# Layer 1 a whole batch behind layer 0, network 0 in the head bank, residuals in rotating buffers

**Trace summary.** The page is one execution under the profiler, slowest core; times in us unless marked ns, Lnnn a source line. Parts: engine busy times, 40 slices in busy tenths (PEclk is TensorE's granted clock), DMA queues, the critical chain, the costliest instruction groups (busy, mean ns, idle before and its releaser), DMA issues.

```text
span 3551.3 us, 54939 instructions
## 1 busy us (share of the span) xinstructions
PE 3004.4 (85%) x20144; PEld 1444.1 (41%) x20144; DVE 2481.0 (70%) x4573; ACT 2564.8 (72%) x5722; POOL 900.7 (25%) x685
## 2 busy tenths in 40 slices
PE   4667898988989798998989898898979889897787
PEld 2333343534444353444434343444435344443243
DVE  2465877868587786858688686868778686866524
ACT  2455787868787786868778686877778687876655
POOL 1131322313132231313232231313233131323100
PEclk7889999999999999999999999999999999998999
DMA  2001001010101101010100101010010101010210
GB/s 77 1 1 45 22 19 55 15 60 17 58 14 41 33 15 60 19 55 19 53 22 15 59 14 55 19 56 18 28 47 15 60 19 53 19 53 10 68 54 21
DMA packets 113449, 122.78 MB, mean 35 GB/s; under 512 B 13427, under 2 KB 86685, under 8 KB 113181
## 3 DMA queue, kind: packets, MB, share of 16 engines
q1 hardware_dynamic: 113180, 119.26, 10.5%
HBM read 64.70 MB, written 54.53 MB: 34 GB/s over the span
## 4 chain that ended last, share of the span: by engine, by line
PE 51%; DVE 22%; ACT 18%; issue 5%; POOL 3%; SPq 1%; DMA 0%; ACTq 0%; DVEq 0%; POOLq 0%
PE pb L611 21%; PE o_bank L611 12%; PE s L611 7%; PE e L611 6%; DVE nmax L1340 5%; ACT ex L1063 3%; PE e L704 3%; DVE stat L1266 2%; PE pb L732 2%; DVE side L1202 2%; DVE scratch L1278 1%; POOL scratch L1443 1%; ACT mlp_h L1020 1%; ACT scratch L996 1%; DVE stat L1237 1%
## 5 line engine op out<-in xcount | busy, mean ns | idle before, releaser
L1340 DVE TENSOR_REDUCE nmax<-s 128x1 f32<-128x512 f32 x1024 | 689.4, 684 | 339.6 <-PE s L611 331.4
L1063 ACT ACTIVATE ex<-s,nmax 128x512 f32<-128x512 f32 x1024 | 700.3, 686 | 188.1 <-DVE nmax L1340 176.0
L611 PE MATMUL o_bank<-ex,vsc 128*64 128x512 f32 x2048 | 514.7, 630 | 14.4 <-POOL vsc L1477 12.2
L611 PE MATMUL s<-qs,ks 96*128 96x512 bf16 x1024 | 390.0, 405 | 148.2 <-ACT ex L1063 137.5
L611 PE MATMUL e<-wqkv,hsh 128*128 128x512 f32 x768 | 457.6, 680 | 51.2 <-ACT scratch L963 31.6
L1477 POOL TENSOR_TENSOR vsc<-vrow,rinv 128x256 f32<-128x256 f32 x256 | 163.6, 639 | 1133.8 <-DVE rinv L1351 1128.7
L1438 POOL TENSOR_TENSOR scratch<-scratch 128x1024 f32<-128x1024 f32 x128 | 301.3, 2354 | 586.5 <-DVE scratch L1247 418.7
L1443 POOL TENSOR_TENSOR scratch<-scratch,stat 128x1024 f32<-128x1024 f32 x128 | 243.9, 1905 | 403.9 <-DVE stat L1259 403.9
L996 ACT ACTIVATE scratch<-pb,stat 128x128 f32<-128x128 f32 x1024 | 292.5, 376 | 56.0 <-DVE stat L1266 56.0
L611 PEld LDWEIGHTS s<-qs,ks 96*128 96x128 bf16 x1024 | 98.7, 99 | 456.5 <-ACT ex L1063 294.4
L611 PE MATMUL pb<-vb,scratch 128*64 128x65 f32 (+1 forms) x2176 | 193.1, 233 | 93.0 <-DVE scratch L1278 58.7
(11 more groups left out here) (196 smaller groups left out, 5707.6 us busy)
## 6 DMA issues: line engine op xcount, KB each, us to landing
parts_store<-side SPq DMA_DIRECT2D x64, 384.0 KB, 2.6
qs<-parts_store SPq DMA_DIRECT2D x128, 192.0 KB, 2.7
ks<-parts_store SPq DMA_DIRECT2D x128, 192.0 KB, 3.2
parts_store<-side SPq DMA_DIRECT2D x64, 256.0 KB, 2.9
parts_store<-side SPq DMA_DIRECT2D x64, 128.0 KB, 2.7
xin<-in_L_attn_x SPq DMA_DIRECT2D x16, 256.0 KB, 3.6
out<-o1T SPq DMA_DIRECT2D x16, 256.0 KB, 3.9
wqkv<-in_L_ffn_wqkv SPq DMA_DIRECT2D x1, 1536.0 KB
```

The source lines that it names most:

```text
L611: return pe.matmul(o, l, r, start=start, stop=stop, skip_group_check=True)
L1063: A(ex[:, w % 2, j, :], s_bank[c % 2][:], ACT.Exp, bias=nmax[:, c % 8:c % 8 + 1], accum_out=rsum[:, w % 2, j:j + 1]).then_inc(GA, 1)
L1340: V.tensor_reduce(nmax[:, c % 8:c % 8 + 1], s_bank[c % 2][:], X, ALU.max, negate=True).then_inc(GV, 1)
```

**Timings so far.**

| what | value |
|---|---|
| time, median of 3 | 3555.42 us |
| profiled execution, its own time | 3553.1 us |
| profiled execution, span of the trace | 3551.3 us |
| TensorE busy (share of the span) | 3004.4 us (85%) |
| ScalarE busy | 2564.8 us (72%) |
| VectorE busy | 2481.0 us (70%) |
| GpSimd busy | 900.7 us (25%) |
| mean granted TensorE clock | 0.940 |
| chain that ended last: TensorE, VectorE, ScalarE, issue | 51%, 22%, 18%, 5% |

**Task.**

```python
xn = layernorm(x)
s = min_gru(xn)                       # gates from xn @ W1, a scan over 512 tokens, then @ W2
for l in range(2):                    # two layers of local attention and a gated network
    h = shift_token(y)                # y starts as xn; half of the features come from the token before
    q, k, v = split(h @ wqkv[l])      # 8 heads of 64
    q, k = rotary(l2norm(q) * qs[l], l2norm(k) * ks[l])
    y = y + local_attention(q, k, v) @ wo[l]          # windows of 64 tokens
    h = layernorm(shift_token(y)) * lg[l] + lb[l]
    a, g = split(h @ w1[l] + b1[l])
    y = y + (a * gelu(g)) @ w2[l] + b2[l]             # "network l"
x = x + s * silu(y)
xn = layernorm(x)
s = attention(xn)                     # 16 heads, all 512 tokens; softmax over the query axis
x = x + s * silu(moe(xn))             # tokens routed to 8 experts; the other outputs are the bias alone
```

**Patch.** The turns are shifted: in turn i, layer 0 works on batch i and its projection, scores and heads come first in their lanes, layer 1's projection, scores and heads on batch i-1 come behind them, network 1 works on batch i-2 and the first norm on batch i+1. The 16-head attention moves from batches i-1 and i-2 to i-2 and i-3, and 8 of its 16 heads (2 before) belong to the earlier turn. The filling phase has four turns instead of two, and the emptying phase four.

Network 0 no longer takes banks a, b and c in rotation but only c, the bank of the heads, in the lane of the heads. It has centred rows of its own, `cent0`, and keeps its squares and inverse roots in rows of `mlp_h`. The residuals `x2`, `x3` rotate over two buffers and the input rows over three; the two copies on GpSimd (`keep0`, `keep1`) are gone. The sine products of the rotation go straight to `l_q`, so VectorE, not GpSimd, waits for the transposes of the tile before. `before(l, b)` names the layer and the batch that come before in a lane. All strings of `ORDER` are new.

```diff
-FIRST = 2
+FIRST, MIXED = 8, 6
...
+def before(l, b):
+    if l:
+        return (0, b + 1) if b < B - 1 else (1, b - 1)
+    return (1, b - 2) if b > 1 else (0, b - 1)
...
-        "p": lane("qkv1", -1, STEPS["qkv1"]) + lane("qkv0", 0, STEPS["qkv0"]),
-        "q": lane("attn1", -1, STEPS["attn1"]) + lane("attn0", 0, STEPS["attn0"]),
-        "r": lane("head1", -1, STEPS["head1"]) + lane("head0", 0, STEPS["head0"]) + lane("post0", 0, STEPS["post0"]),
-        "s": lane("pre", 0, STEPS["pre"]) + lane("gru", -1, STEPS["gru"]) + lane("post1", -1, STEPS["post1"])
-        + lane("keep0", 0, [("x0",)]),
-        "g": lane("glob", -2, second) + lane("glob", -1, values + first),
-        "v": lane("mix", -2, STEPS["mix"]) + lane("keep1", -1, [("x1",)]),
+        "p": lane("qkv0", 0, STEPS["qkv0"]) + lane("qkv1", -1, STEPS["qkv1"]),
+        "q": lane("attn0", 0, STEPS["attn0"]) + lane("attn1", -1, STEPS["attn1"]),
+        "r": lane("head0", 0, STEPS["head0"]) + lane("post0", 0, STEPS["post0"]) + lane("head1", -1, STEPS["head1"]),
+        "s": lane("post1", -2, STEPS["post1"]) + lane("gru", -1, STEPS["gru"]) + lane("pre", 1, STEPS["pre"]),
+        "g": lane("glob", -3, second) + lane("glob", -2, values + first),
+        "v": lane("mix", -3, rest) + lane("mix", -2, mixed),
...
-    turns = {"first": (0, 1), "middle": (i,), "last": (B, B + 1)}[phase]
+    turns = {"first": (-1, 0, 1, 2), "middle": (i,), "last": (B - 1, B, B + 1, B + 2)}[phase]
...
+        xs = [sb(f"x_{n}", [P, N])[:] for n in range(3)]
+        x2s, x3s = ([sb(f"{n}_{k}", [P, N])[:] for k in ("even", "odd")] for n in ("x2", "x3"))
...
+        norm0, norm1 = (cent0[:], mlp_h[:, 1, :], mlp_h[:, 0, :]), (cent[:], sq[:], rstd[:])
...
-                dst = post0_bank(s) if f is post[0] else bank_d
+                dst = bank_c if f is post[0] else bank_d
...
-                        if l == 0:
-                            need(pe, qkv[1], "act", b - 1, ("tk", NT - 1), "t")
+                        prior_l, prior_b = before(l, b)
+                        need(pe, qkv[prior_l], "act", prior_b, ("tk", NT - 1), "t")
...
-                        elif l == 0:
-                            need(pe, head[1], "dve", b - 1, ("wo", NT - 1), "x")
+                        elif l and b < B - 1:
+                            need(pe, post[0], "dve", b + 1, ("y",), "x")
+                        elif l or b > 1:
+                            need(pe, head[1], "dve", b - 1 if l else b - 2, ("wo", NT - 1), "x")
+                        else:
+                            need(pe, post[0], "dve", b - 1, ("y",), "x")
...
-                    o = l_s.rearrange("p (k h d) -> p k h d", k=2, d=DH)
+                    o = l_q.rearrange("p (k h d) -> p k h d", k=2, d=DH)
+                    if t:
+                        need(dve, f, "pe", b, ("tk", t - 1), "t")
...
-                    G.tensor_tensor(l_q, l_c, l_s, ALU.add).then_inc(f.sem["pool"], 1)
+                    G.tensor_tensor(l_q, l_c, l_q, ALU.add).then_inc(f.sem["pool"], 1)
...
-            def keep0_does(b, s):
...
-            def keep1_does(b, s):
```

More of the change, by code:

```diff
@@ L144, in mix_steps @@
             s += [("o", w // 2)]
-    return s + [("proj",), ("gate",), ("store",)]
+    n = MIXED // 2 * 5
+    return s[:n], s[n:] + [("proj",), ("gate",), ("store",)]
 def expert_steps():
@@ L291 @@
-        "pool": ("s11psps3psps8p2sv"),
+        "pe": ("4s2psps3ps3pspqpsqsprpqpqprp2rqpqpq3r4pspsrqp2qprprq2rspsqpsprp2rp2rqprps2prp2rqrp2rpqrqrq2rpqrpqrpr"
+               "pq2pr2qprp2rqrpqprqrp2rqprprqpr2pq2p3r2p3rqrprp2rqpqrprprqrpqrqrprprqrprpqpqprpqrpqprpqprpsqrpqrpqrs"
+               "qrprprqpspsrpr2sqpsrpspsqrpqprprq3rpsrpsrpq3pqspsqs3r2prsgr2gr2srgsgsgprgrqp2gr2qsgrgsgrq2grqv2g2rgq"
+               "gs2gv2grsqgsgv2gsq2gv2grgrgv2gr2gvgrgrgrgr"),
+        "act": ("5s2p3s10p3q3pq3pqprs2qpspqpsprpq3p3qs3pq2sr2qpsps3pqprprsprprp2s2prq3r2p3q2p3qrpq2pqp2q2pqprpqp2qrpq"
+                "2pqprp2qprqprpr3prp2rpr2pqp2qpqprqp2qrq4pqrp2q2pq3pqp2qrpq4p3q2pq2psrq2s2q2prpspqsp2s3pqp2qpr2pq2spr"
+                "psqr2s2pq2pqp2rspsq2sqrp2rspr2sgs2g2p2gps2gp2sr2qgqgq2g2qg2s2gsrgq3gs2gqgsgvgqgsq2g2s2gv3gqgr6gr2gv"),
@@ L297 @@
[L297 to L301, removed]
+        "pe": ("2gpvpgsgpvs2gp2gpvpsgspspqsgpgpsgpvqgspgqprgpqps2gprvqvq2gsrgprpqgsgrqrgprvpgrspgqgsrpqvrqgpgsrqsgpg"
+               "2rpgrpvgsrgpgprpqpspv3gsp2gqpvqpgqp2gprgsgprpgqg2rv2grvs2gsrpgpr2gvr2grv2gsgrgsvrqgsrqgsrgqrgvgrqgrg"
+               "qr2gvrq2rgqg4r2gr"),
@@ new lines @@
+        "act": ("p2gpgsgp2s2p2gv2gpspsgps2psp2gpqpg2qpgpq2pgpvgqsgsg3qgr2pspgpgq2sgvqpgrqgpgspsqgspsqgv2qs2gqrps2pgps"
+                "gsgpgpr4pgp3gqgpvqpgs2qg2psgp2gpgrp2rq2gpsrgprvr2grgpgpgs2g2sv4gs2qgsqvgsrgqsgsg2q2gqr2gq2g2qrq2gr2g"
+                "v"),
+        "dve": ("p2v2gsgsg2pgv3g2s2pvgpq2g2s2p2gps2gqrv2s2grsvpsp2gspgrqvpg2r2g2sgprsgsrvgsqrs2gpspr2gvrgspsprgspsrvq"
+                "2p3spvsrq2g2pgrgprgrsgsv2gsps2gsvsrgr2gsvr2g2s2grv2g2rsgqgvrgrs2grs2gvq2g3r2g3r2gr"),
+        "pool": ("2vpv2pv2p2vs3p2vpv2pvp2s2pv2ps2vs3v"),
@@ L309 @@
[L309 to L312, removed]
+        "pe": ("2gsvsg2pspsgsvsgpspgspsg2pgpqp2gvpqv2gpqgprgpqp2g2rp2gvgrgqgpvpqgsgqgsgrpvrpqpspgsvgqprsprgqgrpgprgs"
+               "grvpqgprpgqsprvprgqvpspgprsgpgrp2gr3gpgrqgpvgsqgrg2rqvrsgrsgrvgr2gpqrpgr2grprpqgvgpqv2grsr2g2rqvgq2g"
+               "rp2gv2gprgqgpgvgrvpgqgpr2pgrqpgrqrvpqpr2gqpqgsgpgsprvs2gs2ps4gvs2gvqsrg2s2gqgvp2gs2grsrv2gsps2gv2gqs"
+               "gvsvsqrvgsrqsqgrq2rgsr3gqrgr2gsr2gsrgr2gr3gv2gsgvgs2gsgv2gv2gs2gs2gsgvsvs2gs2gs2gv2gv2gs2gsgv4gsgv4g"
+               "sgvgv2gs4gvgs2g4xgvxg2x2g4xgvgx3gv4x2g3x2gxvg2x2g2xgxgxgxgvgxgvgv3xgxgxgxgxgx2gv4xgxg2x2gv2gxgv2gv4x"
+               "gxgxgx2gx2gv4x2g3x2gvgxv2g2x2g2x2gv2gx2gv3gv6gv3gv4g4v"),
@@ new lines @@
+        "act": ("sg2sgpgp2s2p2spgpgpgv4p2gqp2g2qpgpgpq2p2gvp2gsrs2gq2gpqpq2pgqgs2gv2spqpgqpsq2spsgrq2pgvpgsp2gpqsrgpg"
+                "qpsq3pgqgvsqg4pgrpgpgs4grg2p2rg2qgvg2pqrsrsg2r2gqv2gsp2gqpgqrp2gspqs4gqsrvgp2q4g2p2gvq2gp3gpgqrpq2pq"
+                "p2gpqgvprgqp2q2pqgp2gsp2sgqpvgs2gs2ps4gsvg2qp2gsgsgqgp2gsr2s2gvsgsg2s4gpsvg3s2qv2qgqrsg2qsgs2gr4gq3g"
+                "rgs2g2s4gsv2gs2g2s3gv2gs2gsg2s4gv2gs2gs3gvgsg2s5gs2gv3gsg2s4gv2gs2g2s3gsx3gv4gx3gv2gx8gvgx6gvgx7gv2g"
+                "x5gv2gx6gvgx6gv5gx2gx4gv7gv2g2v"),
@@ new lines @@
+        "dve": ("vsgpvs2g2s2psgs2gs3p2gvsqgvg2p2gp2gqrgrgvsgpsvgps3gvp2gsrpgqrgp2srv2sgsgs2pr2gqsrgvprp2gsprsvrp2sqpr"
+                "p3s2r2pv2gr2gpr2grsv2g3sprsvgrsqsgrgr2grgpr2gsvsgvgsr2grqr2gv2pgr2gvr4grv3g2pvgqp2grgrvprpgqp2grsgs2"
+                "gvqp2spr2gpv4gvg2srsp2g2s2gsvgs2gs2gv2s2g2sgvg2s2gvq4svrsrsr2sqrs2r3sr2gsr2gsrs3grgsv2g2sgv2gsvgs2gv"
+                "gs2gs3gv4gv2s2gs2g2sgvgsvs4gsv3gs2gsgv4gsgvgsvs2gs4gv2gsgsgsvgxs2gv2g4xgv4xgv5g2xg2xvgv6g4xgv2gv4g4x"
+                "gv2gv5g2xg2xgv4gv2g4xgv4gv2g4xv3gx2gv2gx2gx2gv2gv3gv4g2v"),
@@ L313 @@
+        "pool": ("2v3p2v2p2vps2p2vpv2pv2pspsp2vpsvs2vp3v2pv2pvp2v2pvs3v3svs7vs24v"),
     },
@@ L371, in build @@
         flows = {name: Flow(name, sem) for name in STEPS}
-        pre, gru, glob, mix, keep0, keep1, expert = (
-            flows[n] for n in ("pre", "gru", "glob", "mix", "keep0", "keep1", "expert"))
+        pre, gru, glob, mix, expert = (flows[n] for n in ("pre", "gru", "glob", "mix", "expert"))
         qkv = flows["qkv0"], flows["qkv1"]
@@ L420, in build @@
         stat = sb("stat", [P, 112])
-        scratch = sb("scratch", [P, 7168])
+        scratch = sb("scratch", [P, 6144])
         sc = lambda at, n: scratch[:, at:at + n]
-        l_qk, l_c, l_s, l_q = (sc(1024 * i, 1024) for i in range(4))
+        l_qk, l_c, l_q = (sc(1024 * i, 1024) for i in range(3))
         l_sq = l_c
-        prob = [sc(4096 + 512 * i, 512).rearrange("p (h n) -> p h n", n=P) for i in range(2)]
-        probT = [sc(5120 + 512 * i, 512).rearrange("p (h n) -> p h n", n=P) for i in range(2)]
-        o_row, oT = sc(6144, INNER), sc(6656, INNER).rearrange("p (r n) -> p r n", r=PAIRS)
+        prob = [sc(3072 + 512 * i, 512).rearrange("p (h n) -> p h n", n=P) for i in range(2)]
+        probT = [sc(4096 + 512 * i, 512).rearrange("p (h n) -> p h n", n=P) for i in range(2)]
+        o_row, oT = sc(5120, INNER), sc(5632, INNER).rearrange("p (r n) -> p r n", r=PAIRS)
         side = sb("side", [P, 7, N])
@@ L574, in step @@
                     load_x(i + 1)
+                if has(i - 3):
+                    for g in range(FIRST // G1 + 2, GROUPS):
+                        load_stack(i - 3, g)
+                if i == B + 1:
+                    load_experts()
                 if has(i - 2):
-                    for g in range(FIRST // G1 + 2, GROUPS):
+                    store_parts(i - 2)
+                    load_stack(i - 2, 0)
+                    load_stack(i - 2, 1)
+                    for g in range(2, 4):
                         load_stack(i - 2, g)
[L578 to L583, removed]
-                if has(i - 2):
[L585 to L591, removed]
```

(79 more changed lines are left out.)

108 lines of the change are left out of this document (41 added, 67 removed).

**Predicted.** The prediction took a loop of waits through network 0 and layer 1's projection to bound the kernel, with no engine full. Its sum was 3555 - 130 (idle time back) + 20 (longer end) = 3445 us, range 3350 to 3565.

**Effect.** Change in run time: -3.7%.

The changed kernel takes 3420.88 us, the median of four runs (3415.61 to 3427.68), against 3555.07 us before: a ratio of 0.9626, 95% interval 0.9606 to 0.9646. It is 134 us faster. The profiled execution took 3421.56 us, its span is 3419.8 us.

What follows compares the result with a forecast made beforehand.

Steps and rivals of the forecast that it cites:

- a term that was too large: Repeating part, 400 to 3200 us: about 40% of TensorE's 322 us idle time back, 130 us.
- one that was left out: TensorE's clock: granted clock 0.93 noted from 1590 to 1650 us, but no size given in the sum.
- one with the wrong sign: End of the kernel: one more turn of latency, an estimated 20 us more.
- The loop: Network 0, layer 1's projection, layer 0's next batch: waits cause the idle time; layer 0 first frees it, 130 us.
- The stretch it was read from: 1590 to 1650 us, TensorE at 78%: few lanes ready, waits pass through VectorE, GpSimd and ScalarE pieces of the recurrence.
- 40% of 322 us of idle time: TensorE from 400 to 3200 us: this share of its idle time comes back, 130 us.
- 20 us more there: End of the kernel: one more turn of latency, partly filled by the recurrence and expert work.
- off the attention banks: Network 0: its own centred rows take it off these banks and the other norms; no separate size.
- a risk in the other direction: Network 0 and both heads queue on one bank; part of the 60 us net loss, 3615 us.
- put at nothing by themselves: Two GpSimd copies removed: worth nothing by themselves, as GpSimd is busy only 771 of 2800 us.
- The other side: Whole kernel: interleaving sets idle time, fixed orders move the waits, 60 us net, 3615 us; slower by over 0.2%: 0.21.

**Why the prediction was right, and which step was wrong.**

The forecast was 3445 us with a range of 3350 to 3565; 3420.88 us was measured. Direction and size were right, the reason was not, and that the size came so near is in part luck: a term that was too large, one that was left out and one with the wrong sign made up for each other.

**What the gain is.** The span is TensorE's busy time plus the time in which the next matmul of its fixed order has no operand yet. The change cut this idle time from 546.9 to 464.5 us, and the time at the lower of TensorE's two clock levels from 426 to 294 us, while the busy time for the same matmuls fell by 49.1 us: 82.4 + 49.1 = 131.5 us, the whole difference of the spans.

**The main cause.** TensorE waits less in its fixed order, and so also runs longer at the higher clock; fixed orders that fit better are enough for that. The old kernel with only the letters of its orders permuted, every wait, buffer and lane as it was, takes 3417.98 us, as fast as the change (3420.88), and shortens the same waits: the local heads wait 117.2 us before, 47.3 so, and 48.7 in the change. The structure adds to it. With both structures ordered by the same kind of search the changed one takes 3344.02 us, 74 us less than the old one, and with a second search of its own it is about 31 us ahead. By subtraction 60 to 103 of the 134 us belong to the orders that came with the change and 31 to 74 to its structure; which share is the larger stays open. Where inside the structure its share lies, in the shifted lanes, the buffers or the split of the 16 heads, was not tried.

**The loop (the step that failed).** The prediction took the idle time for a loop of waits, network 0 to layer 1's projection to layer 0's next projection, through which "the loop no longer passes" after the change. With that loop untouched and only the orders changed, a batch of the old kernel takes 198.0 us instead of 203.5, against 196.8 in the change: the loop did not set the pace. Four GpSimd copies put into one place a batch, as a delay of 4.2 to 4.7 us (GpSimd's added busy time), tell that it is TensorE's fixed order. In network 0 of the old kernel they cost 5.6 us a batch, but in network 1, off that loop, 3.8; in the changed kernel 1.8 in network 0 and, in layer 1's projection, the very part that was to be free, 7.4. Each time TensorE stands before the delayed matmul, for 39.5 to 86.2 us over the run, on account of an engine that is a quarter busy. The Trainium skill, "TensorE: Matmul & The Clock Gate", section "Step-by-step: what each phase is for", says that matmuls stay in program order and only weight loads are pulled ahead. These waits fit it; no run here tests the rule by itself. A list of who follows whom is not yet a bound.

**The stretch it was read from.** The prediction took the 60 us from 1590 us on, where TensorE of the old kernel is 78% busy, for a chain of waits with little work ready. The same row has VectorE busy for 54.3 of these 60 us. That this engine was simply full there is another reading, and no run here separates the two.

**The size in the repeating part.** The prediction expected 40% of 322 us of idle time back, 130 us. Measured are 6.7 us a batch, 108 us over 16, and only about half of that is idle time: 3.3 us a batch (23.9 to 20.6), some 52 us over 16. The other 3.5 us are busy time that shrank (179.6 to 176.2), as TensorE ran longer at the higher clock, 0.97 against 0.96. The prediction names the clock but gives it no term in its sum.

**The end.** The prediction put 20 us more there, for one more turn of latency. The latency is paid at the start: the second batch ends 61.5 us later. But from the end of the thirteenth batch on the kernel takes 442.7 us instead of 561.7. Beyond the 108 us that 16 batches at the new pace save, start and end together save 24 us. TensorE idles less at both: 120.0 against 143.5 us in the first 400 us, 87.4 against 109.0 in the last 619.8. Part of this may be chance: the mean clock of the first 400 us is 0.92 against 0.85 here, but 0.84 to 0.90 over all traces of the old structure and 0.87 to 0.92 over those of the new. The two misses, 22 us too much gain in the middle and 44 us too little at the ends, partly cancel.

**One bank for network 0.** The prediction counted it as a gain (off the attention banks) and as a risk in the other direction. The rows show a price: the first matmuls of the two networks wait 55.1 us against 12.9, and the chain that ended last runs through network 0's norm and gelu. With better orders the wait stays, 67.5 us in the changed structure against 19.2 in the old one. Network 0 was not given its three banks back, and 16 of the 42 us more end with its centred rows, so what the bank alone costs is not shown.

**The copies on GpSimd.** They were put at nothing by themselves. GpSimd's busy time fell by 28.8 us; the copies were not put back alone, so this stays as forecast and unshown.

**The other side** said that the interleaving, not the loop, sets the idle time. The old kernel, faster by 137 us through its orders alone, bears that half out. It then concluded that the waits would only move, for 3615 us; in the change TensorE's waits fell by 82.4 us in all.

**What to carry to other kernels.**

Where every engine runs a fixed order, a delay can cost its length in many places (three of the four tried here), so a 1:1 response to a delay does not show that the delayed piece sets the pace: put the same delay where your theory says it is free, and look first whether shared buffers tie that place to the rest. Before a structure is credited with a gain, order the old structure as carefully as the new one; here that alone matched the change. Count the clock as a term of its own: about 49 of the 131.5 us came by it, and it does not simply follow the idle time. The reordered old structure idles 18 us less than the change, but its clock is 0.948 against 0.957, and so it is as fast and no faster.

**What the runs showed of the hardware.**

A wait of TensorE can cost more than its length, or less. In the changed kernel four GpSimd copies in layer 1's projection, 4.4 us of its busy time a batch (942.9 less 871.9 us, over 16), cost 7.4 us a batch, and the mean granted clock went from 0.957 to 0.940; in the old kernel 4.7 us in network 0 cost 5.6 us, with the clock from 0.940 to 0.933. But in network 1 of the old kernel 4.2 us cost 3.8, though the clock went to 0.930, and in network 0 of the changed one 4.3 us cost 1.8, at 0.950. The reordered new structure idles 37 us less than the change, but is 77 us faster, at a clock of 0.971; the other 40 us are busy time for the same matmuls.

Busy time falls with the time at the lower clock level. Against the kernel before, half of that time, worked out from the mean clocks, is 66 us less in the change, 35 us less in the reordered old structure and 116 us less in the reordered new one; busy time for the same 20144 matmuls is 49, 34 and 89 us less.
